# Two tiles of the attention's output projection change their place in TensorE's order

## The diff under test

The third tile (`t` of 2) moves from the middle of slot 1 to the end of slot 0, behind the second. The fourth moves from behind the transposes of slot 1 to a place behind the slot's first `project`. Nothing is computed otherwise.

```diff
                     turn_rows(g, 1, 1)
                     if ahead:
                         project(nit, ns, 1, 1)
+                    if s == 1 and not first:
+                        multiply_wo(f, 3)
                     if before:
                         turn_probs(g - 1, g, 0)
...
                         turn_x(it + 1)
                     if s == 2 and not first:
                         ffn_turn_normed(f)
-                    if s == 1 and not first:
-                        multiply_wo(f, 2)
                     if s == 0 and not first:
                         multiply_wo(f, 0)
-                    if s == 1 and not first:
-                        multiply_wo(f, 3)
                     if before:
                         values(g - 1, it + (s - 1) // NT, (s - 1) % NT, 0)
                         values(g - 1, it + (s - 1) // NT, (s - 1) % NT, 1)
...
                     if s == 0 and not first:
                         multiply_wo(f, 1)
+                        multiply_wo(f, 2)
                     if s == 2 and not first:
```

## The computation

```python
for i in range(6):
    x = attn_layer(shift_tokens(x), Wqkv[i], ...) + x      # 16 heads of 64, windows of 32, f32
    x = ffn_layer(shift_tokens(x), ...) + x

def attn_layer(x, Wqkv, qs, ksc, Wo):
    q, k, v = split(x @ Wqkv)          # each [b, n, 16 * 64]
    q, k = l2norm(q) * qs, l2norm(k) * ksc       # then rotary tables
    out = local_attention(q, k, v)     # softmax over 64 keys per window of 32
    return out.reshape(b, n, 1024) @ Wo          # the output projection: 1024 -> 128
```

## Baseline

| | |
|---|---|
| time, median of 3 | 1964.14 us |
| profiled execution, own time | 1967.38 us |
| its span | 1965.6 us |
| mean granted TensorE clock | 0.987 |
| TensorE (PE) busy | 1836.7 us, 93% |
| VectorE (DVE) busy | 1739.4 us, 88% |
| ScalarE (ACT) busy | 1644.0 us, 84% |
| GpSimd (POOL) busy | 1073.4 us, 55% |
| output projection, line 1727 | 1536 matmuls, 185.5 us |

### Profiler output for the unedited kernel

How to read it: one execution, slowest core, us unless ns; L and a number is a source line. 1 busy time by engine, 2 the same in 40 slices (tenths; PEclk the granted TensorE clock), 3 DMA queues, 4 the chain that set the end, 5 groups by cost and what they waited for, 6 DMA issues and landing times.

```text
span 1965.6 us, 57017 instructions
## 1 busy us (share of the span) xinstructions
PE 1836.7 (93%) x21486; PEld 1419.2 (72%) x21592; DVE 1739.4 (88%) x3113; ACT 1644.0 (84%) x3063; POOL 1073.4 (55%) x653
## 2 busy tenths in 40 slices
PE   7898888899999999999999999999999999999997
PEld 4455444577778778877877787778778877877785
DVE  6677775999999999999999899999999999999995
ACT  4676665789988998989899889989898899899883
POOL 3533212665575556665555655566656566555551
PEclk9899999999999999999999999999999999999999
DMA  2000001111121111111112111112111021111111
GB/s 82 2 2 2 12 24 46 36 37 37 44 66 38 56 41 39 58 40 46 49 37 66 44 47 49 39 39 69 37 49 53 26 74 34 47 49 40 32 37 47
DMA packets 38565, 82.01 MB, mean 42 GB/s; under 512 B 6936, under 2 KB 17472, under 8 KB 38336
## 3 DMA queue, kind: packets, MB, share of 16 engines
q1 hardware_dynamic: 38336, 78.75, 13.4%
HBM read 20.08 MB, written 2.10 MB: 11 GB/s over the span
## 4 chain that ended last, share of the span: by engine, by line
PE 49%; DVE 11%; ACT 10%; issue 9%; DVEq 0%; POOL 0%; ACTq 0%; POOLq 0%
PE ffn_ps L1727 8%; PE score_ps L1712 7%; PE turn_ps L1695 6%; PE proj_ps L1655 5%; PE turn_ps L1670 5%; PE proj_ps L1656 4%; PE proj_ps L1657 4%; PE ffn_ps L1754 3%; PE turn_ps L1679 3%; PE ffn_ps L1760 3%; ACT q_diag L1268 2%; DVE turned L891 2%; DVE ready L906 2%; DVE probs L916 1%; PE ffn_ps L1745 1%
## 5 line engine op out<-in xcount | busy, mean ns | idle before, releaser
L577 POOL TENSOR_TENSOR unit<-unit,table 128x1024 f32<-128x1024 f32 x192 | 509.8, 2675 | 416.6 <-ACT squares L1234 256.9
L582 POOL TENSOR_TENSOR probs<-probs,rrow 128x512 f32<-128x512 f32 x192 | 365.0, 1901 | 210.9 <-DVE rrow L927 210.8
L1655 PE MATMUL proj_ps<-wqkv_hi,shift_lo 128*128 128x512 f32 x576 | 302.7, 526 | 16.0 <-POOL wqkv_lo L553 10.7
L906 DVE TENSOR_TENSOR ready<-turned,rnorm 128x1024 f32<-128x1024 f32 x192 | 244.9, 1297 | 25.1 <-PE turn_ps L1670 20.6
L1670 PE MATMUL turn_ps<-ident,ready 128*128 128x128 f32 x1536 | 224.8, 274 | 28.8 <-ACT q_diag L1268 25.5
L1670 PEld LDWEIGHTS turn_ps<-ident,ready 128*128 128x128 f32 x1536 | 182.2, 141 | 85.1 <-issue 59.7
L1227 ACT ACTIVATE unit<-proj_ps 128x512 f32<-128x512 f32 x384 | 230.8, 602 | 14.6 <-PE proj_ps L1657 8.6
L1283 ACT ACTIVATE probsT<-turn_ps 64x512 f32<-64x512 f32 x384 | 227.4, 592 | 16.1 <-PE turn_ps L1679 11.7
L1712 PE MATMUL score_ps<-kT,q_diag 128*64 128x64 f32 x6144 | 223.7, 226 | 16.1 <-issue 15.7
L1712 PEld LDWEIGHTS score_ps<-kT,q_diag 128*64 128x64 f32 x6144 | 197.0, 139 | 53.0 <-issue 53.0
L897 DVE TENSOR_TENSOR turned<-turned,unit 128x1024 f32<-128x1024 f32 x192 | 233.3, 1216 | 2.1 <-POOL unit L577 2.1
(11 more groups left out here) (188 smaller groups left out, 3945.6 us busy)
## 6 DMA issues: line engine op xcount, KB each, us to landing
v_odd<-v_even SPq DMA_DIRECT2D x96, 384.0 KB, 3.5
v_odd<-v_even SPq DMA_DIRECT2D x72, 128.0 KB, 3.4
xcur<-XB SPq DMA_DIRECT2D x23, 256.0 KB, 3.6
gelu<-in_wqkv SPq DMA_DIRECT2D x14, 256.0 KB, 3.3
wo_s<-in_wo SPq DMA_DIRECT2D x6, 512.0 KB, 3.9
gelu<-in_wqkv SPq DMA_DIRECT2D x6, 512.0 KB, 3.8
mid<-mid SPq DMA_DIRECT2D x24, 112.0 KB, 2.1
w_s<-in_w SPq DMA_DIRECT2D x6, 384.0 KB, 3.9
```

The costliest lines, as they stand in the source:

```text
L577: pool.tensor_tensor(qk_rows(s, j), qk_rows(s, j), heads(row, H), ALU.mult).then_inc(own_out, 1)
L582: pool.tensor_tensor(probs[:, j], probs[:, j], each(rrow[:, j], 2 * WIN), ALU.mult).then_inc(probs_out, 1)
L906: dve.tensor_tensor(ready[:, j], turned[:, j], each(rnorm[:, s % 2, j * H:(j + 1) * H], DH), ALU.mult).then_inc(rotary_out, 1)
L1655: pe.matmul(there, shift_lo[:, tile], high, start=True, stop=False)
```

## Expected

The prediction took TensorE to bound the steady part; two added waits of 1.5 and 1.2 us an item, over 22 items, gave 59 us at most, 54 us after a tenth off: 2018 us, range 1992 to 2040.

## Timing with the edit

The kernel now needs 3.2% more time.

The changed kernel takes 2026.78 us, the median of 5 runs (2024.41 to 2032.36), against 1964.14 us: 62.6 us more, a ratio of 1.0325 with a 95% interval of 1.0307 to 1.0344. Of the 24 items 22 have both the moved tiles and the input's transposes; by these 22 it is 2.85 us an item.

The account below looks back on a forecast made before the run.

Parts of the forecast that it names:

- TensorE bounds the steady part, so a stall that it gains there lasts: Whole steady part: TensorE is busy in nine tenths or more of nearly every slice, so a stall gained there lasts.
- moving work costs nothing: Third and fourth output projection tiles, 3.74 us together: moving them adds no work, so no cost was counted for it.
- Without the tiles the values wait about 1.5 us.: Slot 1, behind the transposes: the values' first half hides 0.97 of ScalarE's 2.46 us of copying; TensorE stands about 1.5 us.
- ScalarE comes late to q_diag, 1.2 us more wait.: End of the slot: ScalarE starts its copies up to 3.74 us later, so TensorE's wait for q_diag grows about 1.2 us.
- The sum: TensorE's waits for the probabilities' copy and for q_diag: 2.7 us an item, in 22 of 24 items, 59 us at most.
- The tenth that was taken off for other slots: Other slots: their waits absorb a tenth of the 59 us, which leaves 54 us.
- The way to the other side: ScalarE and VectorE follow, values don't wait, q_diag's 0.86 us an item goes: 19 us, 1945 us; chance of faster 0.05.

## Review

### Why the time came out as forecast, and the reason did not

The forecast was 2018 us, 1992 to 2040, and the measured 2026.78 us lie inside. The direction and the size held; the mechanism that it named is not what costs the time.

**The cause.** An item of the pipeline takes some 66 us and has two stretches. From the feed-forward matmuls of slot 2 to the scores and the input's transposes of slot 1, the chain of waits stays on TensorE in an ordinary item, and work put in there is paid in full. From the transposes to the next feed-forward matmuls, which wait for the GELU of slot 2, two ways run side by side. TensorE's, through the two tiles and the values to ScalarE's copies, set the length in 15 of 19 items of the kernel before, 23.95 us in one of them. The other, by VectorE's own list and ScalarE's GELU, takes 23.40 us in the changed kernel, and VectorE is busy for 97% of the stretch in both. So the two tiles cost only about 0.55 us an item where they stood, and the change put them where they cost all of their time. In one ordinary item the first stretch grew from 41.85 to 45.40 us and the second shrank only from 23.95 to 23.40. The proof is the price of the same work on either side: with seven of eight products of both tiles left out (3.27 us an item, about 75 us in all), the kernel before became 0.5% faster, 1953.26 us, and the changed one fell from 2026.78 to 1964.99 us, level with the kernel before. Moving both tiles only from behind the transposes to directly ahead of them, with the rest of the order kept, cost as much as the whole change, 2026.95 us.

**"TensorE bounds the steady part, so a stall that it gains there lasts", and moving work costs nothing.** This step failed. It was read from busy shares of nine tenths in nearly every slice, an average over both stretches. Up to the transposes TensorE does bound the item, and there the moved tiles cost 3.55 us, which the prediction put at nothing because the change adds no work. Behind the transposes it bounded the item by only 0.55 us, so a stall that comes with the tiles' leaving need not last. No busy share tells this: the weight loads are busy for 34.17 of 41.85 us in the first stretch of the kernel before, 82%, and for 18.16 of 23.95 us in the second, 76%. The Trainium skill says on its page "Perfetto Trace Analysis", "Identifying the Most-Contended Engine", that busy matmul time is no good measure of how near TensorE is to its limit, and names the share of the weight loads among the measures to use instead. The two differ here, 93% against 72% over the whole span; which is the better one, no run here shows. The same page, under "Optimization Strategy", has kernels whose most-contended engine changes over time. The chain of this kernel agrees: it leaves TensorE and comes back to it in each item.

**"Without the tiles the values wait about 1.5 us."** The wait came, 1.43 us an item, and cost nothing. Even with it the values end 3.58 us behind the transposes in one item, against 5.51 us with the two tiles in between. With ScalarE copying the second half of the probabilities ahead of the transposes' result, the wait was gone and the changed kernel took 2030.46 us. With the transposes moved ahead by about 1.8 us of TensorE's work it was nearly gone, and the time was 2022.55 us.

**"ScalarE comes late to q_diag, 1.2 us more wait."** This step failed in its size: ScalarE's wait for the transposes did grow, from 1.3 to 2.76 us in the items looked at, but TensorE's for `q_diag` only from 16.4 to 19.5 us over 19 items, 0.16 us each. It, too, lies behind the transposes and not in the changed kernel's chain.

**The sum.** The 2.7 us an item came from two waits behind the transposes; the measured 2.85 us come from the work put ahead of them, 3.55 us in an ordinary item, less the 0.55 us that came off behind them. That the two numbers are close is chance. The tenth that was taken off for other slots is shown by no run. For the third tile alone the same reasoning would have missed: it keeps the fourth tile as cover for the values and leaves at most 0.9 us an item, 20 us in all, but moving only the third tile cost 30.0 us (1994.74 us).

**The way to the other side** had VectorE with slack enough to follow. VectorE had next to none: it waited 1.35 us an item more for the scores and 1.7 us more for k's transposes (50.7 against 17.7 us over 19 items), and its list behind them was nearly as long as before, 22.80 us busy against 23.28.

What stays open: the chain ends the second stretch with ScalarE, which copies, loads the GELU's table and computes it. No run tells what VectorE's share of that stretch's length is and what ScalarE's. In 4 of the 19 items of the kernel before, the chain leaves TensorE ahead of the transposes, by ScalarE, and in about one item of each layer ScalarE holds the chain of both kernels for up to 26 us of the first stretch. What the change costs in these was not measured apart; the mean of 2.85 us holds them.

### What to carry to other kernels

Before a piece of work is moved in the order of an engine, follow the chain of waits through one period and mark where it changes engines, and look how long the way beside it is. Work of the old engine behind the hand-over is worth only what its way is longer than the other, here 0.55 of 3.74 us; ahead of it the same work was paid in full, whatever its busy share said. A wait that a change creates is a cost only if the chain runs through it; taking the wait away, or taking the moved work out on either side, tells the two apart. A total that comes out right doesn't confirm the mechanism.

### What was not expected of the hardware

TensorE's busy time rose from 1836.7 to 1872.9 us with the same matmuls, which looks like waiting that is counted as work. In part it is a gap in the records. The trace of the kernel before has 21486 matmuls for 21592 weight loads, the trace after 21592 of both, and 96 of the 106 that are missing are matmuls of the mask (line 1706, 96 records before and 192 after). Where one is missing, TensorE seems idle ahead of the scores, 15.7 us in all. What makes up the other 20 us isn't shown; waiting can hide under a matmul's modelled end.

Between two traces without a gap, busy time followed the work: with the products left out of the changed kernel it fell from 1872.9 to 1808.6 us, by 64 us, and the weight loads from 1417.5 to 1350.7 us, by 67 us. So the counts are to be compared before the busy times are.
